# Row tiles in place of zero-padded operands for the token-mix and low-rank products of a recurrent attention kernel on eight cores

## The chip, the cores and the metric

The program runs on the 8 cores of one Trainium2 chip. Each core does its own share and nothing is exchanged between them. The metric is the device time of the slowest core in microseconds (us); lower is better. Engines are named as in the profile: PE is TensorE's matmul, PEld its weight load, DVE is VectorE, ACT ScalarE, POOL GpSimd, SP SyncE, which issues the DMAs.

## What is computed

A layer norm, then a recurrent time mix (a delta-rule state S of 64 x 64 for each of 4 heads), multiplied by the SiLU of a small mixture of experts, plus the residual. x is 2 x 2048 x 256. Cut to what the change touches:

```python
x_last = shift(x);  dx = x_last - x
xm  = x + dx * x_miu
mix = jnp.tanh(xm @ x_A).reshape(Bn, Tn, 6, 32)
miu = lambdas + jnp.einsum('btgk,gkc->gbtc', mix, x_B)      # six products with K = 32
xd  = x[None] + dx[None] * miu
r_in, w_in, k_in, v_in, a_in, g_in = xd
w = -softplus(-(w_miu + jnp.tanh(w_in @ w_A) @ w_B)) - 0.5  # K = 64
k = k_in @ kW.T + jnp.tanh(k_in @ k_A) @ k_B                # K = 64
...                                                         # v, r, gate, a_gate
S = S * exp(w) + (S @ -k) outer (k * a_gate) + v outer kk;  y = S @ r
```

All matmuls are in float32.

## The kernel before

Each core gets 512 tokens of one sequence as its own and the 1536 ahead of them as history (zeros for cores whose history is shorter). It works in tiles of 256 tokens: tiles 0 to 5 are history, tiles 6 and 7 are its own. The program is a software pipeline of ten steps, written out by hand. In step s the front stage (mixes, projections, norms) works on tile s-1, the rec stage (Gram products at six levels l and the inverse of a triangular matrix, 64 tokens long) on tile s-2, and the chain stage (four chunks that pass the state on) on tile s-3. Expert work (`base`, `lora`, `diff`, `down`) is put in between. Each engine has an instruction stream of its own and runs it in order; semaphores join them. So the order of the calls in `tile(step)` of an engine is the order on that engine.

The places that matter here, with the lines of the profile:

- `miu(pair)` (L412) multiplies `mixt`, the tanh of the mixes, with `w["x_B"]`. Pair 0 gives the mixes of w and k (k = 0 into PSUM bank FA, k = 1 into FB_), pair 1 those of a and v, pair 2 (own tiles only, steps 7 and 8) those of r and g. Each mix has 32 rows, at partitions `X_ROWS = (0, 64, 32, 96, 0, 64)`. The weight tile is 128 rows tall and zero outside its 32 rows, so each product runs over all 128. A mix is two products (c = 0, 1) of 128 x 128 weights by 256 tokens. The code orders them k = 0 (c = 0, 1), then k = 1 (c = 0, 1), and signals `miu_mm` after each k.
- DVE's `mixed(k)` (L1441, two instructions for each k) waits for that signal and reads the bank; `mixed_sum` (L1448) and POOL's `mixed` (L1266) make xd from it.
- `wk_B()` (L440, L442) multiplies `h_wk` with w_B (upper 64 rows) into FB_ and with k_B (lower 64) onto the sum in FA, zero-padded in the same way, and signals `wk_B_mm`. ACT's `kraw_` (L1001, L1002) and `sig_` (L987) wait for that; so does POOL's `mixed(4)` in the own steps.
- On PE, `miu(1)` stands between `inv_x(1)` (L557) and `inv_off(1)` (L568); behind these come `sa(1)` (L630), `level(3)` (L546), and `inv_x(2)` (L557), which waits for DVE's `add_off(1)` (L1623). DVE does `mixed(2)`, `mixed(3)`, `mixed_sum(2)`, `add_off(1)` in this order.
- `wk_B` stands between `inv_off(3)` and `inc(2)` (L655). `inc(2)` waits for ACT's `sa_out(2)` (L1077), which stands on ACT behind `pack_gram(4)` (L1046).
- `keep_clock(n)` (L306) are products without use that keep PE busy.
- In step 8 `miu(0)` is split: its first half stands ahead of `level(0)`, its second behind `sa(0)`.

At the start POOL zeroes w["x_B"] (128 x 1536) and w["wk_B"] (128 x 512), then the big buffers (L1378), and SP waits for the zeroed weights before it loads into them. DVE zeroes `mixt` too.

Of the kernel before, what the change touches and what calls it, by code (L numbers as in the profile page):

```python
# [79 lines left out]
def program(nc, x, par, weights, consts, out):  # L80
    ctx = ExitStack()
    with ctx:
# [31 lines left out]
        spread_zeroed = ctx.enter_context(nc.semaphore("spread_weights_zeroed"))  # L114
        zeroed_late = ctx.enter_context(nc.semaphore("big_buffers_zeroed"))

        w = {k: sb("w_" + k, list(v.shape)) for k, v in weights.items() if k not in ("x_B", "wk_B")}

        w["x_B"] = sb("w_x_B", [128, 6, C])
        w["wk_B"] = sb("w_wk_B", [128, 2, C])  # L120
# [130 lines left out]
        def parts(k):  # L251

            if k == "x_B":
                return [(w[k][row:row + 32, i, :], weights[k][i]) for i, row in enumerate(X_ROWS)]
            if k == "wk_B":
                return [(w[k][64 * i:64 * i + 64, i, :], weights[k][i]) for i in range(2)]
            return [(w[k][:], weights[k]) if k in w else (cst[k][:], consts[k])]
# [5 lines left out]
        NZ = 5  # L263
# [28 lines left out]
        def _(pe):  # L292
# [103 lines left out]
            def miu(pair, halves=(0, 1)):  # L396
                if pair == 0:
                    wait(pe, "mixt_done", 1)
                    wait(pe, "v_done", 0)
                    wait(pe, "bkt_done", 0)  # L400
                    wait(pe, "mixf_done", 4)
                elif pair == 1:
                    wait(pe, "mx_0_done", 2)
                    wait(pe, "mx_1_done", 2)
                else:
                    wait(pe, "mixf_done", 4)
                    wait(pe, "bonus_done", 0)
                    wait(pe, "gate_done", 0)
                    pe.wait_ge(S("y1_read"), 1)
                for k in halves:  # L410
                    for c in range(2):
                        last = mm((OWN_BANKS if pair == 2 else (FA, FB_))[k][:, c * 256:(c + 1) * 256],  # L412
                                  w["x_B"][:, 2 * pair + k, c * 128:(c + 1) * 128], mixt[:, pair // 2, :], start=True, stop=True)
                    last.then_inc(S("miu_own_mm" if pair == 2 else "miu_mm"), 1)
# [21 lines left out]
            def wk_B():  # L436
                wait(pe, "hwk_done", 1)
                wait(pe, "ha_done", 1)
                for c in range(2):
                    mm(FB_[:, c * 256:(c + 1) * 256], w["wk_B"][:, 0, c * 128:(c + 1) * 128], h_wk[:], start=True, stop=True)  # L440
                for c in range(2):
                    last = mm(FA[:, c * 256:(c + 1) * 256], w["wk_B"][:, 1, c * 128:(c + 1) * 128], h_wk[:], start=False, stop=True,  # L442
                              skip_group_check=True)
                last.then_inc(S("wk_B_mm"), 1)
# [331 lines left out]
            def tile(step):  # L776
# [59 lines left out]
                if own_r_:  # L836
                    of_front(lambda: miu(0, (0,)))
                elif step == 2:
                    keep_clock(4, w["oW"])
# [3 lines left out]
                of_front(lambda: miu(0, (1,) if own_r_ else (0, 1)))  # L843
# [414 lines left out]
        def _(pool):  # L1258
# [116 lines left out]
            for k in ("x_B", "wk_B"):  # L1375
                nc.gpsimd.memset(w[k][:], 0.0).then_inc(spread_zeroed, 1)
# [7 lines left out]
        def _(dve):  # L1384
# [468 lines left out]
            v.memset(mixt[:], 0.0).then_inc(zeroed, 1)  # L1853
# [5 lines left out]
        def _(sp):  # L1859
            def load(i):  # L1860
                for k in GROUPS[i]:
                    if k in ("x_B", "wk_B"):
                        sp.wait_ge(spread_zeroed, 1 if k == "x_B" else 2)
                    for dst, src in parts(k):
                        sp.dma_start(dst, src).then_inc(loaded_by[i], 16)
# [109 lines left out]
```

## Time and profile before

| | |
|---|---|
| three timed runs | 448.3, 450.15, 450.96 us; median 450.15 |
| profiled execution | span 446.0 us on its slowest core (core 2); the cores lie between 440.0 and 446.0. It has no separate time of its own: the median of the timed runs lies 4.15 us above its span |
| PE busy | 403.9 us (91%) |
| DVE / ACT / POOL busy | 300.4 / 221.7 / 174.5 us |
| chain of work that ended last | PE 66%, DVE 18%, ACT 9%, issue 5% of the span |

The chain is the path of waits followed back from the last instruction: where PE has a piece in it, PE was not waiting then. Each float32 matmul of the program is two MATMUL records and two LDWEIGHTS records in the trace, called passes here; so x8 in a row for L412 is four products. Times within the span are counted from its start.

### The profile page before, as it was taken

What the parts mean: (1) busy time and instruction counts of PE and PEld (TensorE: products, weight loads), DVE (VectorE), ACT (ScalarE), POOL (GpSimd) and SP (SyncE); (2) the same over time, 40 slices, a digit from 0 to 9 for tenths busy, and PEclk for the clock granted to TensorE, in tenths of its full rate; (3) what the DMA queues carried; (4) which work ended last, traced back from release to release, by engine and by line L of the source; (5) the groups of instructions that cost most, each with busy time, mean ns of one, the idle gap of its engine ahead of it and who ended that gap; (6) DMA issues with size and microseconds to landing.
All of it is one profiled execution on the core that took longest, in us unless ns stands there. A gap on an engine that the chain in (4) does not pass through costs nothing.

```text
span 446.0 us, 14854 instructions; the slowest of 8 cores (440.0 to 446.0 us)
## 1 busy us (share of the span) xinstructions
PE 403.9 (91%) x6384; PEld 327.6 (73%) x6384; DVE 300.4 (67%) x604; ACT 221.7 (50%) x521; POOL 174.5 (39%) x223
## 2 busy tenths in 40 slices
PE   5998698989879999999999978997899997999996
PEld 4876566777767788778878766885677886878884
DVE  5667976696776666957694778475884566444476
ACT  2175436844682478347645774456234544325433
POOL 9203432265133433551474256501575115344031
PEclk9998998999899999999999999999999998999999
DMA  5980010000000000000000000000000000000001
GB/s 127 272 280 0 1 27 1 1 4 3 1 1 1 4 3 1 3 3 3 2 2 4 3 1 3 1 4 2 0 3 3 1 1 1 2 3 3 1 14 36
DMA packets 6417, 9.28 MB, mean 21 GB/s; under 512 B 1680, under 2 KB 4432, under 8 KB 6096
## 3 DMA queue, kind: packets, MB, share of 16 engines
q1 hardware_dynamic: 6352, 8.33, 6.7%
q8 instruction: 51, 0.84, 0.8%
q14 instruction: 14, 0.11, 0.1%
HBM read 7.80 MB, written 0.52 MB: 19 GB/s over the span
## 4 chain that ended last, share of the span: by engine, by line
PE 66%; DVE 18%; ACT 9%; issue 5%; DMA 1%; POOL 0%; DVEq 0%; POOLq 0%; ACTq 0%
PE ps L546 9%; PE ps L412 6%; PE ps L611 4%; PE ps L464 4%; PE ps L433 3%; PE ps L351 3%; PE ps L630 3%; PE ps L306 3%; PE ps L622 3%; DVE gm L1578 3%; DVE gm L1582 3%; PE ps L568 3%; DVE ar L1594 2%; DVE mtmp L1441 2%; PE ps L557 2%
## 5 line engine op out<-in xcount | busy, mean ns | idle before, releaser
L1286 POOL TENSOR_TENSOR bk<-bk,tot 128x256 f32<-128x256 f32 x96 | 93.1, 990 | 144.4 <-PE ps L546 144.4
L1046 ACT ACTIVATE gl<-gm 32x128 f32<-32x128 f32 x160 | 49.4, 309 | 83.7 <-DVE gm L1582 54.9
L1594 DVE TENSOR_TENSOR ar<-ar,tot 128x512 f32<-128x512 f32 (+1 forms) x48 | 44.3, 923 | 59.0 <-PE ps L546 58.4
L546 PE MATMUL ps<-ar,bk 128*64 128x64 f32 (+1 forms) x1536 | 66.8, 240 | 10.5 <-DVE gm L1578 4.7
L546 PEld LDWEIGHTS ps<-ar,bk 128*64 128x64 f32 x1536 | 59.5, 139 | 17.5 <-issue 9.2
L1314 POOL TENSOR_TENSOR bk<-kh,rootd 128x512 f32<-128x512 f32 x8 | 10.1, 1265 | 84.0 <-DVE kh L1531 84.0
L412 PE MATMUL ps<-mixt,w_x_B 128*128 128x256 f32 x144 | 37.0, 400 | 4.7 <-ACT mixt L970 4.4
L1441 DVE SCALAR_TENSOR_TENSOR mtmp<-ps,prm,dx 128x256 f32<-128x256 f32 x72 | 30.7, 478 | 13.4 <-PE ps L412 12.8
L412 PEld LDWEIGHTS ps<-mixt,w_x_B 128*128 128x128 f32 x144 | 27.3, 198 | 9.2 <-issue 4.6
L1582 DVE COPY_PREDICATED gm<-c_mask_g,ps 128x512 f32<-128x512 int32 x36 | 32.6, 905 | 0.0
L611 PE MATMUL ps<-state,ar 128*64 128x64 f32 x320 | 27.1, 228 | 3.1 <-DVE state L1633 3.0
L611 PEld LDWEIGHTS ps<-state,ar 128*64 128x64 f32 x320 | 21.6, 137 | 10.0 <-issue 5.0
L1072 ACT ACTIVATE pp<-ps 64x256 f32<-64x256 f32 x32 | 12.0, 375 | 26.6 <-PE ps L622 26.5
L1077 ACT ACTIVATE zb<-ps 64x256 f32<-64x256 f32 x32 | 12.1, 378 | 24.5 <-PE ps L630 24.2
L955 ACT ACTIVATE relu<-ps,prm 128x256 f32<-128x256 f32 x32 | 13.4, 471 | 20.3 <-PE ps L358 20.1
L630 PE MATMUL ps<-pp,tinvT 64*64 64x64 f32 x256 | 21.6, 224 | 1.4 <-ACT pp L1072 1.4
L622 PE MATMUL ps<-zb,gm 64*64 64x64 f32 x256 | 21.8, 226 | 0.0
L630 PEld LDWEIGHTS ps<-pp,tinvT 64*64 64x64 f32 x256 | 17.2, 134 | 6.0 <-issue 3.5
L557 PE MATMUL ps<-tinv,gl 32*32 32x32 f32 x1024 | 14.7, 194 | 6.1 <-ACT gl L1046 5.5
L1578 DVE COPY_PREDICATED gm<-c_mask_g,ps 128x1024 f32<-128x1024 int32 x12 | 19.9, 1655 | 0.0
L1291 POOL TENSOR_TENSOR dec<-state,tot_chunk 128x128 f32<-128x128 f32 x31 | 13.7, 442 | 15.5 <-DVE state L1633 15.5
L1266 POOL TENSOR_TENSOR xd<-mtmp,xnc 128x512 f32<-128x512 f32 x12 | 16.2, 1354 | 8.3 <-DVE mtmp L1441 8.3
(190 smaller groups left out, 854.0 us busy)
## 6 DMA issues: line engine op xcount, KB each, us to landing
x_in<-x SPq DMA_DIRECT2D x6, 256.0 KB, 5.2
w_wi<-w_wi_dram SPq DMA_DIRECT2D x1, 1024.0 KB, 8.8
w_wo<-w_wo_dram SPq DMA_DIRECT2D x1, 1024.0 KB, 11.8
x_own<-x SPq DMA_DIRECT2D x2, 256.0 KB, 6.4
w_lora_B<-w_lora_B_dram SPq DMA_DIRECT2D x1, 512.0 KB, 9.6
out<-xmt SPq DMA_DIRECT2D x4, 128.0 KB, 1.8
w_kW<-w_kW_dram SPq DMA_DIRECT2D x1, 256.0 KB, 4.3
w_vW<-w_vW_dram SPq DMA_DIRECT2D x1, 256.0 KB, 5.7
```

The costliest lines, as they stand in the source:

```text
L412: last = mm((OWN_BANKS if pair == 2 else (FA, FB_))[k][:, c * 256:(c + 1) * 256], w["x_B"][:, 2 * pair + k, c * 128:(c + 1) * 128], mixt[: ...
L546: last = mm(dst, bk[:, g, c, j, k, :], rhs, start=True, stop=True)
L557: last = mm(CB[o:o + 32, col:col + 32], gl[l % 2][o:o + 32, g, c, :], left(tinv[o:o + 32, g, c, :, :], 1 << l), start=True, stop=True)
L611: last = mm(bank[rows:rows + 64, col + h * N:col + (h + 1) * N], ar[steps["chain"] % 2][:, h % 2, a, g, h // 2, j * STEPS:(j + 1) * STEPS] ...
L622: last = mm(CH[o:o + 64, h * N:(h + 1) * N], gm[steps["chain"] % 2][v_rows:v_rows + 64, 1 - j, g, h // 2, h % 2, 0, :], z[v_rows:v_rows + ...
L630: last = mm(CH[o:o + 64, h * N:(h + 1) * N], tinvT[steps["chain"] % 2][o:o + 64, g, h // 2, h % 2, :], pp[o:o + 64, g, h * N:(h + 1) * N], ...
L1046: A(gl[l % 2][o:o + 32, :, :, :].rearrange("p g c (q n m) -> p (g c q) n m", q=2, m=m), right(gm[steps["rec"] % 2][o:o + 32, b, :, :, :, 0 ...
L1286: tt(v, v, d, ALU.mult).then_inc(S(f"bk{k}_scaled"), 1)
L1441: run(v.scalar_tensor_tensor(mtmp[:, k % 4, c, :], (OWN_BANKS if k >= 4 else (FA, FB_))[k % 2][:, c * 256:(c + 1) * 256], prm[:, P_LAM + 2 ...
L1578: run(v.copy_predicated(dst, msk.to_broadcast([128, 32, HALF // m, m]), src), "g_stored")
L1582: run(v.copy_predicated(dst, msk.to_broadcast([128, 16, HALF // m, m]), src), "g_stored")
L1594: run(v.tensor_tensor(a, a, tv.unsqueeze(1).unsqueeze(3).to_broadcast([128, 2 * queries, 4 * n, m]), ALU.mult), "ar_scaled")
```

## The change

The products use only the rows that hold something: 32 for a mix, 64 for w_B and k_B. The weight tiles keep their places (x_B) or are packed one under the other (wk_B: 128 x 256 in place of 128 x 2 x 256). The loops are turned inside out, so that neighbouring products lie in different rows of the array and write different banks: c outside, k inside. The memsets of the two weight tiles and of `mixt`, and SP's waits for them, are gone; wk_B is loaded by one DMA in place of two. In step 8 `miu(0)` is no longer split and stands whole ahead of `level(0)`.

```diff
-            def miu(pair, halves=(0, 1)):
+            def miu(pair):
...
-                for k in halves:
-                    for c in range(2):
+                for c in range(2):
+                    for k in range(2):
+                        r = slice(X_ROWS[2 * pair + k], X_ROWS[2 * pair + k] + 32)
                         last = mm((OWN_BANKS if pair == 2 else (FA, FB_))[k][:, c * 256:(c + 1) * 256],
-                                  w["x_B"][:, 2 * pair + k, c * 128:(c + 1) * 128], mixt[:, pair // 2, :], start=True, stop=True)
-                    last.then_inc(S("miu_own_mm" if pair == 2 else "miu_mm"), 1)
+                                  w["x_B"][r, 2 * pair + k, c * 128:(c + 1) * 128], mixt[r, pair // 2, :], start=True, stop=True)
+                        if c == 1:
+                            last.then_inc(S("miu_own_mm" if pair == 2 else "miu_mm"), 1)
...
                 for c in range(2):
-                    mm(FB_[:, c * 256:(c + 1) * 256], w["wk_B"][:, 0, c * 128:(c + 1) * 128], h_wk[:], start=True, stop=True)
-                for c in range(2):
-                    last = mm(FA[:, c * 256:(c + 1) * 256], w["wk_B"][:, 1, c * 128:(c + 1) * 128], h_wk[:], start=False, stop=True,
-                              skip_group_check=True)
+                    mm(FB_[:, c * 256:(c + 1) * 256], w["wk_B"][0:64, c * 128:(c + 1) * 128], h_wk[0:64, :], start=True, stop=True)
+                    last = mm(FA[:, c * 256:(c + 1) * 256], w["wk_B"][64:128, c * 128:(c + 1) * 128], h_wk[64:128, :],
+                              start=False, stop=True, skip_group_check=True)
...
                 if own_r_:
-                    of_front(lambda: miu(0, (0,)))
+                    of_front(lambda: miu(0))
...
                 experts(base)
-                of_front(lambda: miu(0, (1,) if own_r_ else (0, 1)))
+                if not own_r_:
+                    of_front(lambda: miu(0))
                 inc(0)
...
-            for k in ("x_B", "wk_B"):
-                nc.gpsimd.memset(w[k][:], 0.0).then_inc(spread_zeroed, 1)
...
-            v.memset(mixt[:], 0.0).then_inc(zeroed, 1)
```

Only PE's order moves. The first place is `wk_B` with what stands around it, in every step from 3 to 8. PE before (L568 is `inv_off(3)`, L440 and L442 are `wk_B`, L655 is `inc(2)`, L546 `level(5)`):

```order
L630 MATMUL ps<-pp,tinvT 64x64 x4
L568 MATMUL ps<-xb,turned 32x32 x16
L440 MATMUL ps<-h_wk,w_wk_B 128x256 x2
L442 MATMUL ps<-h_wk,w_wk_B 128x256 x2
L655 MATMUL ps<-zb,bkt 64x64 x4
L546 MATMUL ps<-ar,bk 64x64 x16
```

PE after, the same place (lines are three or so lower: L438 and L439 are the two products of `wk_B`, L652 is `inc(2)`):

```order
L627 MATMUL ps<-pp,tinvT 64x64 x4
L565 MATMUL ps<-xb,turned 32x32 x16
L438 MATMUL ps<-h_wk,w_wk_B 128x256
L439 MATMUL ps<-h_wk,w_wk_B 128x256
L438 MATMUL ps<-h_wk,w_wk_B 128x256
L439 MATMUL ps<-h_wk,w_wk_B 128x256
L652 MATMUL ps<-zb,bkt 64x64 x4
```

The four products stay where they were; they now alternate between the two banks. In `miu` the order within the four changes in the same way, and its row (x4 of one line) looks the same before and after. The second place is the start of step 8 on PE, before (L412 is `miu(0)`, L546 `level(0)` and `level(1)`, L630 `sa(0)`, L655 `inc(0)`, L306 `keep_clock(2)`):

```order
L501 MATMUL ps<-rr,bk 64x64 x32
L412 MATMUL ps<-mixt,w_x_B 128x256 x2
L546 MATMUL ps<-ar,bk 64x128 x16
L630 MATMUL ps<-pp,tinvT 64x64 x4
L412 MATMUL ps<-mixt,w_x_B 128x256 x2
L655 MATMUL ps<-zb,bkt 64x64 x4
L306 MATMUL ps<-w_oW 128x256 x2
L546 MATMUL ps<-ar,bk 64x128 x16
```

And after (L409 is `miu(0)`, L543 the levels, L302 `keep_clock(2)`):

```order
L498 MATMUL ps<-rr,bk 64x64 x32
L409 MATMUL ps<-mixt,w_x_B 128x256 x4
L543 MATMUL ps<-ar,bk 64x128 x16
L627 MATMUL ps<-pp,tinvT 64x64 x4
L652 MATMUL ps<-zb,bkt 64x64 x4
L302 MATMUL ps<-w_oW 128x256 x2
L543 MATMUL ps<-ar,bk 64x128 x16
```

The second half of `miu(0)` has moved from behind `sa(0)` to the place of the first half; nothing else has.

## Rows read from the trace of the kernel before

**Rows 1.** The page: span, and each engine's busy time, share, instructions.
```profile
span 446.0 us, 14854 instructions; the slowest of 8 cores (440.0 to 446.0 us)
PE 403.9 (91%) x6384; PEld 327.6 (73%) x6384; DVE 300.4 (67%) x604; ACT 221.7 (50%) x521; POOL 174.5 (39%) x223
```
**Rows 2.** The view of the cores: span and mean granted TensorE clock.
```profile
core 1: 440.0 us, clock 0.988
core 2: 446.0 us, clock 0.973
```
**Rows 3.** Page, costliest groups: count | busy us, mean ns | idle before, releaser.
```profile
L412 PE MATMUL ps<-mixt,w_x_B 128*128 128x256 f32 x144 | 37.0, 400 | 4.7 <-ACT mixt L970 4.4
...
L412 PEld LDWEIGHTS ps<-mixt,w_x_B 128*128 128x128 f32 x144 | 27.3, 198 | 9.2 <-issue 4.6
```
**Rows 4.** Timeline of step 5, products in two column halves: start, us, instruction.
```profile
191.96 0.38 PE L423 MATMUL ps<-xd,w_w_A 128*64 128x256 f32 x1
191.97 0.38 PE L423 MATMUL ps<-xd,w_k_A 128*64 128x256 f32 x1
```
**Rows 5.** The chain in order of time: start, us, piece (steps 1, 5, 9).
```profile
15.03 1.73 PE ps L412 x8
...
185.56 1.92 PE ps L412 x8
...
362.61 1.09 PE ps L501 x64
```
**Rows 6.** Timeline of step 5 behind `miu(1)`, DVE and PE.
```profile
186.66 1.74 DVE L1441 SCALAR_TENSOR_TENSOR mtmp<-ps,prm,dx 128x256 f32<-128x256 f32 x4
188.92 0.28 DVE L1623 TENSOR_TENSOR tinv<-tinv,ps 128x128 f32<-128x128 f32 x1
189.49 0.45 PE L557 MATMUL ps<-tinv,gl 32*32 32x32 f32 x32
```
**Rows 7.** The chain in step 5 around `miu(0)`.
```profile
176.01 1.92 PE ps L351 x8
177.94 0.88 PE ps L412 x4
...
178.84 0.95 DVE mtmp L1441 x3
```
**Rows 8.** Timeline of step 5 behind `wk_B`, ACT and PE.
```profile
199.02 1.30 ACT L1046 ACTIVATE gl<-gm 32x128 f32<-32x128 f32 x4 [2.25 <-DVE gm L1582]
200.34 0.38 ACT L1077 ACTIVATE zb<-ps 64x256 f32<-64x256 f32 x1
...
200.78 0.45 PE L655 MATMUL ps<-zb,bkt 128*64 128x64 f32 x8
```
**Rows 9.** Timeline of steps 1 and 2, ACT around the end of `wk_B`.
```profile
25.41 0.85 ACT L925 ACTIVATE rstd<-mv,eps 128x2 f32<-128x2 f32 x4
27.14 0.60 ACT L1001 ACTIVATE xm<-ps 128x512 f32<-128x512 f32 x1 [0.88 <-PE ps L442]
...
69.39 0.60 ACT L1001 ACTIVATE xm<-ps 128x512 f32<-128x512 f32 x1 [0.52 <-PE ps L442]
```
**Rows 10.** Timeline of steps 7 and 8, PE.
```profile
274.17 1.99 PE L412 MATMUL ps<-mixt,w_x_B 128*128 128x256 f32 x8
287.16 1.97 PE L474 MATMUL ps<-xd,w_rW 128*128 128x256 f32 x8 [0.21 <-POOL xd L1266]
...
315.29 2.05 PE L546 MATMUL ps<-ar,bk 128*64 128x128 f32 x32 [0.72 <-DVE gm L1578]
```
**Rows 11.** Stretches of step 2: length, busy us of PE, PEld, DVE, ACT, POOL, then PEclk.
```profile
50.00:54.00 4.00, 1.28 (x47) 1.17 (x50) 3.93 (x7) 1.48 (x5) 1.54 (x3) 1.00 0.00 0
54.00:58.00 4.00, 4.00 (x64) 3.06 (x63) 2.17 (x6) 1.82 (x6) 1.67 (x2) 0.57 0.00 0
```
**Rows 12.** Timeline, `miu(1)` of step 2; DVE at the start.
```profile
54.40 3.47 PE L412 MATMUL ps<-mixt,w_x_B 128*128 128x256 f32 x8
...
6.56 2.62 DVE L1412 TENSOR_SCALAR xn<-x_in,mv,rstd 128x256 f32<-128x256 f32 x2
```

More of the change, by code:

```diff
@@ L113, in program @@
         zeroed = ctx.enter_context(nc.semaphore("buffers_zeroed"))
-        spread_zeroed = ctx.enter_context(nc.semaphore("spread_weights_zeroed"))
         zeroed_late = ctx.enter_context(nc.semaphore("big_buffers_zeroed"))
-        w = {k: sb("w_" + k, list(v.shape)) for k, v in weights.items() if k not in ("x_B", "wk_B")}
+        w = {k: sb("w_" + k, list(v.shape)) for k, v in weights.items() if k != "x_B"}
         w["x_B"] = sb("w_x_B", [128, 6, C])
-        w["wk_B"] = sb("w_wk_B", [128, 2, C])
         cst = {k: sb("c_" + k, list(v.shape), v.dtype) for k, v in consts.items()}
@@ L254, in parts @@
                 return [(w[k][row:row + 32, i, :], weights[k][i]) for i, row in enumerate(X_ROWS)]
-            if k == "wk_B":
-                return [(w[k][64 * i:64 * i + 64, i, :], weights[k][i]) for i in range(2)]
             return [(w[k][:], weights[k]) if k in w else (cst[k][:], consts[k])]
@@ L262, in program @@
         ZEROED_LATE = (*gm, state, *tinvT, *ar)
-        NZ = 5
+        NZ = 4
         block = ctx.enter_context(nc.Block())
@@ L1861, in load @@
                 for k in GROUPS[i]:
-                    if k in ("x_B", "wk_B"):
-                        sp.wait_ge(spread_zeroed, 1 if k == "x_B" else 2)
                     for dst, src in parts(k):
@@ L1917 @@
     x_b = a["attn_x_B"][MIX_ORDER]
-    wk_b = np.stack([a["attn_w_B"], a["attn_k_B"]])
+    wk_b = np.concatenate([a["attn_w_B"], a["attn_k_B"]], 0)
     weights = {
```

## The prediction

> **What bounds the kernel now.** I read the page first, then the cores [rows 2]. PE is busy for 403.9 of 446.0 us [rows 1], so PE looks like the bound, and L412 (`miu`) alone has 37.0 us of it [rows 3]. But busy time says only how much could go. What goes is decided by what each product is followed by, so next I read the chain in order of time, then the timeline of one typical step (step 5, 174 to 216 us), and asked of every PE piece behind a changed product: had PE waited before it, and how long had its input been there? Work on the chain swings between PE and DVE with ACT several times in each step, and the changed products stand near the turns. That, and not the 91%, decides.
>
> **What one product costs.** Between neighbours of the same shape a group of 8 passes takes 1.73 us [rows 5], which is 0.216 us for each pass. Between 32 x 32 products it takes 1.92 us [rows 5]: a change of tile size costs 0.19 us, in and out together. Weight loads (198 ns each) [rows 3] lie below the passes.
>
> **What it costs after.** No row shows 32-row tiles with 128 columns, so I bound it. Nearest above in size: two matmuls in different column halves start 7 ns apart and run together for 0.38 us [rows 4]. Nearest in kind: L501 uses four tiles, two in rows and two in columns, into two banks; its 64 passes take 1.09 us, 17 ns each [rows 5], though one pass over 64 tokens takes 0.216 x 64/256 = 0.054 us. That is over three at a time, which column halves alone can't give, so rows do overlap when the banks differ. So I take pairs of passes at 0.216 us: 4 pairs, 0.87 us, in place of 1.73; the group saves 0.86 us. The other bound is no saving, if the weight loads of the two tiles come one after the other: 8 x 0.198 = 1.58 us, a saving of 0.15. L501's loads evidently didn't, so I take the first. The Trainium skill (TensorE: Matmul & The Clock Gate, Part 3) says the same of row groups, that matmuls in distinct ones run concurrently.
>
> There are 16 groups of `miu(0)` and `miu(1)`, 2 of `miu(2)` and 8 of `wk_B` (8 front tiles, 2 of them own): 26 x 0.86 = 22 us less for PE, if all of it came through.
>
> One thing doesn't get earlier at all. k = 0 used to be ready after its own 4 passes; now it is ready after 4 pairs, the same moment. Only k = 1 comes 0.86 us sooner. And DVE needs 1.74 us for the four instructions that read the two banks [rows 6], 0.87 for each k, so it reaches k = 1 just when that used to arrive. So DVE's side of every `miu` stays as it is: the saving is PE's alone, and counts only where PE is next to be late.
>
> **Where it comes through, place by place.**
>
> - *`miu(0)`*, all steps. Behind it the chain is DVE's: L412 k = 0, then DVE mtmp at 178.84 [rows 7]. Gain 0. In steps 4, 5 and 6 `base` (L351) stands right ahead, the same tile shape so far; now the size changes, and k = 0 comes later by that 0.19 us. Loss 3 x 0.19 = 0.6. In step 8 the whole group takes as long as the first half did (0.88), so `level(0)` is not later; the gap where the second half stood goes to waiting, since DVE's mask copy L1578 already makes `level(1)` wait 0.72 us [rows 10].
> - *`miu(1)`*. The chain has it in full, 1.92 us [rows 5], and PE work follows. But two pieces later comes `inv_x(2)` at 189.49, and DVE's L1623, which it needs, ends at 188.92 + 0.28 = 189.20 [rows 6]. With the hand-over of about 0.06, PE can gain 0.22 us there, and waits out the other 0.64. In steps 4 to 6: + 3 x 0.22 = 0.7, which just pays the loss above. In steps 3, 7 and 8 PE waits there for DVE already or nearly so: 0 to 0.1. In step 2 the clock was at half when `miu(1)` ran, 3.47 us [rows 12], and k = 1 arrived late for DVE; there I take 0.4. In step 1 it is DVE-bound again, and the filler behind it gives back what DVE leaves.
> - *`wk_B`*. Chain again, but `inc(2)` follows. It starts at 200.78, and its input, ACT's L1077, ends at 200.34 + 0.38 = 200.72 [rows 8]; that stands behind ACT's packing (L1046, 199.02, 1.30), which hangs on `level(4)`, ahead of `wk_B`. A faster `wk_B` finds that door shut: 0 in steps 3 to 8. Steps 1 and 2 have no chain stage. In step 2 ACT sat 0.52 us idle before L1001 waiting for `wk_B` [rows 9]: + 0.5. In step 1 ACT is free at 25.41 + 0.85 = 26.26 and starts L1001 at 27.14 [rows 9]; less the 0.19 for a change of size and what DVE's statistics slip, + 0.7.
> - *`miu(2)`*, steps 7 and 8 (the first at 274.17) [rows 10]. Behind it come only `inv_off(2)`, `wk_A`, `kW` and `level(4)`, whose inputs DVE and POOL have finished well before. PE is the late one. + 0.86 each, 1.7. In step 7 POOL's xd for r, which waits for `wk_B_mm`, comes sooner too, and own_r's wait of 0.21 [rows 10] goes: + 0.2.
> - *Memsets, DMAs.* SP issued the weights one after another and PE found them loaded, so earlier issues bring nothing. The first xn (2.62 us for two, beside the memsets of POOL) [rows 12] may end 0.1 sooner; 1.3 at best, half of it, if both get clear of POOL.
>
> Sum: 0.1 + 0.7 (step 1) + 0.9 (step 2) + 0.1 (steps 3 to 6, - 0.6 + 0.7) + 1.1 (step 7) + 0.9 (step 8) = **3.8 us**, one sixth of the 22. Span 446.0 - 3.8 = 442.2. The median of the timed runs lies 4.15 above the span, so 450.15 - 3.8 = 446.35; I say **446.5 us**.
>
> **A rule against the change.** The trace shows 0.19 us for a change of tile size in and out. The Trainium skill's page TensorEngine Tiling (Array Packing), Key Properties, says that changing the tiling mode drains TensorE; the trace agrees. By it alone the 3 places behind `base` lose, as counted, and the other groups, which already have neighbours of other sizes, lose nothing.
>
> **The rivals.**
>
> - *More falls of the clock.* PE loses 22 us of work and the span only 3.8, so PE will stand still some 18 us more. PE had 1.28 us of work between 50 and 54 us, and then the granted clock was 0.57 on average to 58 [rows 11], that is at 1.2 GHz for most of it; `miu(1)` took 3.47 instead of 1.92 there, 1.5 us more. The cores tell the same: 6.0 us of span for 0.015 of mean clock [rows 2]. The new gaps ask for it at `level(1)` of step 8 (0.72 idle becomes about 1.5) and of step 7; in steps 4 to 6 PE keeps more than half of its work around every gap. One or two falls more on the slowest core give 448 to 449.5: within 0.5%. **Slower** needs four more, 6 us: 450.15 - 3.8 + 6 = 452.4.
> - *The products don't overlap*, or their loads don't. Then the groups keep 1.6 to 1.9 us, and k = 0 is now ready after six passes, not four, 0.43 us later for DVE in the 16 groups of `miu(0)` and `miu(1)`, behind which DVE is mostly the late one: 16 x 0.43 = 7 us slower, 457. L501 speaks against it. The same edit, with this one fact changed, ends on the other side.
> - *PE's busy time is the bound*: all 22 us come through, 428. The shut doors at `inv_x(2)` and `inc(2)` speak against it. The Trainium skill's tiling page gives up to 2x for a contraction of 64 or less, which for these groups would be this case.
>
> **How the numbers follow.** About 0.5% is what a measurement of this kernel can tell from no change, 2.25 us: faster is below 447.9, slower above 452.4. My sum with at most one fall more that is partly hidden: 0.60, from 444.5 to 447.9. Falls that eat it up to within 0.5%: 0.28. Falls beyond: 0.04. No overlap: 0.05. PE-bound: 0.03. Faster 0.63, same 0.28, slower 0.09. The range takes the first case with the startup's better bound (444.0) and two falls more (450.0).
>
> **What would show it.** Right: the L412 groups (L409 then) at about 1.06 us between 32 x 32 products, their count 144, PE busy down by about 20 us and its share to near 87%; DVE's mtmp no earlier behind `miu`; PE waiting 0.6 us for L1623 before `inv_x(2)` and 0.8 us for ACT's L1077 before `inc(2)` in steps 4 to 6, where before there was no wait; steps 4 to 6 as long as before; steps 7 and 8 shorter by about 1 us each. Wrong: groups at 1.9 us; steps 4 to 6 shorter by over 0.5 us each (then a door was not shut); or a granted clock lower on most cores.

## The result: 0.66% slower

The changed kernel takes 451.1 us (median of 20 runs, 449.3 to 477.7), the kernel before 448.6 us in the runs beside it. The ratio is 1.0066, with an interval of 1.0045 to 1.0088. I had forecast 446.5 us (444.0 to 450.0), so both sign and range were missed. The forecast took its start from the median of three runs, 450.15; from the 448.6 of the twenty its 3.8 us would have led to 444.8. Executions in which one die was disturbed are left out of ratios and of the table below.

The page of the profiled execution after the change, then two of its cores (span and mean granted clock), against [rows 1] and [rows 2]:

```profile
span 447.8 us, 14848 instructions; the slowest of 8 cores (438.7 to 447.8 us)
...
PE 394.2 (88%) x6384; PEld 316.2 (71%) x6384; DVE 300.7 (67%) x603; ACT 221.5 (49%) x521; POOL 174.5 (39%) x221
```
```profile
core 0: 447.8 us, clock 0.943
...
core 6: 438.7 us, clock 0.973
```

PE lost only 9.7 us of busy time, because other products now run at 1.2 GHz for longer. The clock is the news: before, the cores had 0.973 to 0.988, and now 0.943 to 0.973. The fastest core is faster than any in the profile before, and the slowest is slower than any.

The group of 8 passes, against [rows 3]; then the chain of core 0 in step 5 up to `miu(1)`, all at full clock (it falls at 185.8), against [rows 5] and [rows 7] (start, us, piece):

```profile
L409 PE MATMUL ps<-mixt,w_x_B 32*128 32x256 f32 x144 | 21.9, 422 | 5.0 <-ACT mixt L968 4.4
```
```profile
176.18 1.11 PE ps L409 x8
177.29 0.93 DVE mtmp L1437 x3
178.85 1.10 DVE xd L1444
...
184.27 1.06 PE ps L409 x8
```

The overlap is there: 1.06 us instead of 1.92, as worked out. The waits of PE in that step (core 0, 171 to 213 us) show the doors. At `inc(2)` it waits 0.8 us for zb, as forecast. But the 1.2 us wait stands at the first inverse product, before `miu(1)`, where it was 0.74 before. The wait forecast ahead of `inv_x(2)`, 0.6 us, is 0.5 on core 1, whose step 5 has no fall (last line):

```profile
PE ps L554 <- ACT gl L1044: 1.2, 1, 1.2
PE ps L652 <- ACT zb L1075: 0.8, 1, 0.8
...
PE ps L554 <- DVE tinv L1619: 0.5, 1, 0.5
```

Before the change no core's clock fell between 136 and 300 us. Now it falls there on every core. Core 0, before and after (length, PE busy, PEclk, DMA share, GB/s):

```profile
136.00:300.00 164.00, 156.83 (x2899) 1.00 0.01 3
136.00:300.00 164.00, 151.32 (x2836) 0.94 0.01 2
```

That is not the whole of it. A mean core of the profile has 37.6 us at 1.2 GHz, against 19.3 before. Of the 18.3 us more, 7.3 lie between 36 and 136 us (steps 2 and 3 and the start of step 4), 5.5 between 136 and 250, 4.3 between 250 and 300, and 1.2 elsewhere. The experiments below follow mainly the falls from 136 us on.

On core 3, `miu(1)` of step 5 stands just ahead of a fall: timeline, then stretches:

```profile
182.67 0.45 PE L554 MATMUL ps<-tinv,gl 32*32 32x32 f32 x32 [1.26 <-ACT gl L1044]
183.05 1.13 PE L409 MATMUL ps<-mixt,w_x_B 32*128 32x256 f32 x8
184.11 0.55 PE L565 MATMUL ps<-xb,turned 32*32 32x32 f32 x32
184.59 1.11 PE L627 MATMUL ps<-pp,tinvT 64*64 64x64 f32 x8
185.63 1.97 PE L543 MATMUL ps<-ar,bk 128*64 128x64 f32 x32
```
```profile
181.00:184.30 3.30, 2.04 (x76) 1.00 0.00 0
184.30:191.10 6.80, 6.80 (x142) 0.50 0.01 2
```

The same place of the kernel before (core 0):

```profile
183.30 0.45 PE L557 MATMUL ps<-tinv,gl 32*32 32x32 f32 x32 [0.74 <-ACT gl L1046]
183.68 2.00 PE L412 MATMUL ps<-mixt,w_x_B 128*128 128x256 f32 x8
185.60 0.46 PE L568 MATMUL ps<-xb,turned 32*32 32x32 f32 x32
185.99 0.68 PE L630 MATMUL ps<-pp,tinvT 64*64 64x64 f32 x8
186.59 1.15 PE L546 MATMUL ps<-ar,bk 128*64 128x64 f32 x32
```
```profile
181.45:184.75 3.30, 2.56 (x70) 1.00 0.00 0
184.75:191.55 6.80, 6.80 (x166) 1.00 0.02 5
```

PE was at work for 62% of the 3.3 us ahead of the fall, where it had 78% before. At 1.2 GHz the eight 64x64 passes then take 1.11 us instead of 0.68 and `level(3)` 1.97 instead of 1.15.

**All executions together.** Every timed run lists span and clock of its 8 cores, so one profile need not carry the argument. This table takes means over the executions of each kernel (before: 130 of them). "At 0.98" is where a straight line through all its cores' spans and clocks stands at clock 0.98: an estimate of what the kernel would take on a core with the clock of before. Ratios are to the runs of before on the same chip.

| kernel | clock | mean core, us | slowest core, us | at 0.98, us | ratio, interval |
|---|---|---|---|---|---|
| before | 0.981 | 442.7 | 446.4 | 443.0 | |
| after | 0.953 | 444.7 | 449.4 | 437.5 | 1.0066 (1.0045-1.0088) |
| e1 rows, old order | 0.950 | 445.9 | 449.7 | 437.7 | 1.0072 (1.0045-1.0099) |
| e2 half the tokens | 0.968 | 442.4 | 446.4 | 439.0 | 0.9998 (0.9973-1.0023) |
| e3 tiles of 64 | 0.969 | 442.6 | 447.3 | 439.7 | 1.0013 (0.9981-1.0045) |
| e4 miu(2), wk_B | 0.978 | 440.3 | 444.2 | 439.3 | 0.9948 (0.9912-0.9983) |
| e5 four held | 0.972 | 446.9 | 451.0 | 444.0 | 1.0107 (1.0064-1.0151) |
| e6 e4, held, step 7 | 0.980 | 444.7 | 447.9 | 444.8 | 1.0034 (1.0002-1.0066) |
| e7 order alone | 0.980 | 447.0 | 450.0 | 446.9 | 1.0087 (1.0052-1.0122) |
| e8 miu(0), miu(1) | 0.957 | 447.3 | 452.7 | 440.7 | 1.0165 (1.0122-1.0207) |
| e9 two held | 0.961 | 444.3 | 450.2 | 438.1 | 1.0072 (1.0038-1.0107) |
| e10 e4, held, step 8 | 0.980 | 442.6 | 446.1 | 442.5 | 0.9979 (0.9952-1.0007) |
| e11 and step 2 | 0.979 | 443.0 | 446.0 | 442.9 | 0.9976 (0.9959-0.9993) |
| e12 miu(1) padded | 0.970 | 443.9 | 447.9 | 441.1 | 1.0021 (0.9997-1.0046) |
| e13 miu(1) rows | 0.974 | 441.9 | 444.5 | 440.0 | 0.9961 (0.9932-0.9990) |
| e14 held twice | 0.971 | 443.5 | 447.6 | 440.5 | 1.0018 (0.9978-1.0059) |
| e15 e4, 32 rows | 0.979 | 440.1 | 442.9 | 439.9 | 0.9927 (0.9895-0.9959) |
| e16 e4, steps 1, 8 | 0.975 | 441.1 | 444.1 | 439.4 | 0.9943 (0.9911-0.9975) |
| e17 GpSimd waits | 0.953 | 443.9 | 448.9 | 434.6 | 1.0067 (1.0044-1.0089) |
| e18 miu(0) padded | 0.968 | 441.5 | 445.0 | 437.7 | 0.9975 (0.9944-1.0007) |

So at an equal clock the change is worth 5.5 us. That figure is the line's: of the changed kernel's 144 core spans (18 executions) only 5 have a clock of 0.975 or more, with 438.1 us on average, and the two lines differ in slope, so that at 0.972, where both kernels have cores (439.3 and 446.5 us), it is 7.2. By the lines the lower clock takes back 7.4: within the changed kernel a core loses 2.7 us per 0.01 of clock, and 0.027 of it is gone. That leaves the mean core 1.9 us longer. Falls hit some cores more than others, and the slowest sets the time: it stands 4.8 us above the mean instead of 3.7. 1.9 + 1.1 = 3.0 us, which is the whole result.

### The profile page after: what moved, and what is told of

It reads as the page before. It is cut to its first block, busy times and chain, and to the rows that moved or that the text cites. A ratio compares the mean times of both kernels' runs of the same rounds, so it can differ in the third digit from the quotient of the medians.

```text
span 447.8 us, 14848 instructions; the slowest of 8 cores (438.7 to 447.8 us)
## 1 busy us (share of the span) xinstructions
PE 394.2 (88%) x6384; PEld 316.2 (71%) x6384; DVE 300.7 (67%) x603; ACT 221.5 (49%) x521; POOL 174.5 (39%) x221
## 4 chain that ended last, share of the span: by engine, by line
PE 53%; DVE 15%; ACT 7%; issue 4%; POOL 0%; DVEq 0%
PE ps L543 10%; PE ps L608 4%; DVE gm L1574 3%; PE ps L347 3%; PE ps L619 3%; PE ps L409 3%; PE ps L627 3%; PE ps L431 3%; PE ps L461 3%; DVE mtmp L1437 2%; DVE ar L1590 2%; DVE gm L1578 2%; PE ps L373 2%; PE ps L652 2%; ACT gl L1044 2%
## 5 line engine op out<-in xcount | busy, mean ns | idle before, releaser
L1590 DVE TENSOR_TENSOR ar<-ar,tot 128x512 f32<-128x512 f32 (+1 forms) x48 | 43.4, 904 | 65.7 <-PE ps L543 65.6
L543 PE MATMUL ps<-ar,bk 128*64 128x64 f32 (+1 forms) x1536 | 74.4, 257 | 9.1 <-DVE gm L1574 5.2
L543 PEld LDWEIGHTS ps<-ar,bk 128*64 128x64 f32 x1536 | 66.8, 153 | 16.9 <-issue 9.3
L1437 DVE SCALAR_TENSOR_TENSOR mtmp<-ps,prm,dx 128x256 f32<-128x256 f32 x72 | 29.8, 476 | 12.6 <-PE ps L409 12.2
L409 PE MATMUL ps<-mixt,w_x_B 32*128 32x256 f32 x144 | 21.9, 422 | 5.0 <-ACT mixt L968 4.4
L627 PE MATMUL ps<-pp,tinvT 64*64 64x64 f32 x256 | 22.8, 232 | 1.4 <-ACT pp L1070 1.4
L627 PEld LDWEIGHTS ps<-pp,tinvT 64*64 64x64 f32 x256 | 18.2, 141 | 6.0 <-issue 3.5
L1289 POOL TENSOR_TENSOR dec<-state,tot_chunk 128x128 f32<-128x128 f32 x31 | 15.1, 487 | 15.5 <-DVE state L1629 15.5
L554 PEld LDWEIGHTS ps<-tinv,gl 32*32 32x32 f32 x1024 | 11.8, 112 | 12.9 <-DVE tinv L1606 5.1
L652 PE MATMUL ps<-zb,bkt 128*64 128x64 f32 x248 | 15.6, 243 | 6.0 <-ACT zb L1075 6.0
```

The costliest lines, as they stand in the source:

```text
L543: last = mm(dst, bk[:, g, c, j, k, :], rhs, start=True, stop=True)
L554: last = mm(CB[o:o + 32, col:col + 32], gl[l % 2][o:o + 32, g, c, :], left(tinv[o:o + 32, g, c, :, :], 1 << l), start=True, stop=True)
L627: last = mm(CH[o:o + 64, h * N:(h + 1) * N], tinvT[steps["chain"] % 2][o:o + 64, g, h // 2, h % 2, :], pp[o:o + 64, g, h * N:(h + 1) * N], ...
L652: last = mm(CH[r:r + 64, INC + c * N:INC + (c + 1) * N], bkt[:, g, j, c, r:r + 64], z[:, g, 1 - j, h * N:(h + 1) * N], start=True, stop=True)
L1437: run(v.scalar_tensor_tensor(mtmp[:, k % 4, c, :], (OWN_BANKS if k >= 4 else (FA, FB_))[k % 2][:, c * 256:(c + 1) * 256], prm[:, P_LAM + 2 ...
L1590: run(v.tensor_tensor(a, a, tv.unsqueeze(1).unsqueeze(3).to_broadcast([128, 2 * queries, 4 * n, m]), ALU.mult), "ar_scaled")
```

## The experiments

**Rows or pauses.** Theory A: the clock falls because the products use few rows of the array. Theory B: because TensorE has less to do and pauses more. Four kernels went first.

```
# e1: rows as in the change, order as before
for k in halves:
    r = slice(X_ROWS[2 * pair + k], X_ROWS[2 * pair + k] + 32)
    for c in range(2):
        last = mm(..., w["x_B"][r, ...], mixt[r, pair // 2, :], ...)
```


> The products of the mixes read 32 rows and those of wk_B 64, as in the changed kernel, but they keep the order of before (both passes of k = 0, then both of k = 1), so that neighbours stand in the same rows and nothing overlaps. TensorE's work then takes as long as before (a group of 8 passes near 1.8 us), and its pauses are no longer than before. Theory A (the clock falls because these products use few rows of the array): falls of the granted clock between 136 and 300 us on several cores, as in the changed kernel, mean clock 0.94 to 0.97, time 1.007 to 1.02 of before, since the overlap that paid for part of it is gone. Theory B (the clock falls because overlap leaves TensorE idle for longer): clock 0.97 to 0.99 and no fall between 136 and 300 us, time 0.997 to 1.003.

Ratio 1.0072, clock 0.950. By its expectation that is A, but the timeline shows that the premise was false (core 0, step 5):

```profile
184.01 0.45 PE L558 MATMUL ps<-tinv,gl 32*32 32x32 f32 x32 [1.24 <-ACT gl L1047]
184.39 1.14 PE L413 MATMUL ps<-mixt,w_x_B 32*128 32x256 f32 x8
```

The 8 passes overlap in the old order too (1.14 us, and PE busy 396.1 us). In that trace the signals of k = 0 and of k = 1 are carried by the last two of the 8 passes to start, 14 ns apart. In the program k = 0's last pass is the fourth, so passes of k = 1 started ahead of it. So the rows alone do the work of the change, the alternation nothing, and this run tells A from B not at all.

```
# e2: 128 rows, alternated, half the columns
n = 256 if first else 128
mm(bank[:, c * 256:c * 256 + n], w["x_B"][:, ...], mixt[:, pair // 2, 0:n], ...)
```


> The operands are padded as before and fill 128 rows, the passes of k alternate, and each pass takes 128 tokens in place of 256 (after the first tile of each kind): half of the tokens of the mixes and of wk_B is left out. A group of 8 passes then takes near 0.9 to 1.1 us, so TensorE has about as little work and as long pauses as in the changed kernel, but with all rows in use. Theory A (few rows): clock as before, 0.97 to 0.99, no or hardly a fall between 136 and 300 us, time 0.985 to 0.996. Theory B (pauses): clock 0.94 to 0.97 with falls between 136 and 300 us on several cores, time 1.002 to 1.012.

```
# e3: as the change, in tiles of 64 rows, zeros kept inside them
r = slice(X_ROWS[2 * pair + k] // 64 * 64, X_ROWS[2 * pair + k] // 64 * 64 + 64)
```


> The changed kernel with row tiles of 64 in place of 32 for the mixes: each product keeps the zeros of the other product of its pair of row quarters (64 rows read, 32 of them zero), the two of a pair stand in different halves of the array and alternate. Overlap, TensorE's busy time and its pauses should be those of the changed kernel (a group near 0.9 to 1.1 us). Theory A (few rows): the falls between 136 and 300 us are gone or rare, clock 0.965 to 0.985, time 0.99 to 0.998. Theory B (pauses): clock 0.94 to 0.97 and time 1.003 to 1.01, as in the changed kernel.

These two do tell. e2 leaves out half of the tokens of these products. PE's busy time, page of each, is like that of the changed kernel, or less:

```profile
PE 391.2 (88%) x6384; PEld 322.1 (72%) x6384; DVE 300.6 (68%) x604; ACT 221.7 (50%) x521; POOL 176.8 (40%) x223
...
L414 PE MATMUL ps<-mixt,w_x_B 128*128 128x128 f32 (+1 forms) x144 | 24.4, 316 | 4.8 <-ACT mixt L974 4.4
```
```profile
PE 392.7 (87%) x6384; PEld 314.2 (70%) x6384; DVE 301.6 (67%) x604; ACT 221.5 (49%) x521; POOL 176.5 (39%) x223
```

Their clocks are 0.968 and 0.969. Before has 0.981 and after 0.953. Their times, 0.9998 and 1.0013, lie between the ranges given for A and for B, so both theories hold in part. With all rows in use, less work alone costs about 0.013 of clock. Going from 64 to 32 rows at equal work and overlap (e3 against after) costs 0.016.

The place says it more sharply. Step 5 takes 41.85 us in e3 as after the change, with the same wait and the same overlap (core 0):

```profile
180.94 0.46 PE L558 MATMUL ps<-tinv,gl 32*32 32x32 f32 x32 [1.25 <-ACT gl L1048]
181.32 1.13 PE L413 MATMUL ps<-mixt,w_x_B 64*128 64x256 f32 x8
```

Yet between 136 and 250 us no fall begins on any core of e3 or e2. After the change one does on six cores, in e1 on all eight.

```
# e4: miu(2) and wk_B alternated in tiles of 64; miu(0), miu(1) as before
if pair == 2:
    for c in range(2):
        for k in halves:
            r = slice(64 * k, 64 * k + 64)
```


> Only the two products of the own tiles' mixes (miu(2)) and those of wk_B are alternated, in row tiles of 64; those of miu(0) and miu(1) stay padded to 128 rows and in the order of before. By the doors found in the traces the gain in steps 1, 2, 7 and 8 (about 3 us) is kept. Theory A (few rows): clock as before, 0.97 to 0.99, time 0.992 to 0.997. Theory B (pauses): wk_B's shorter work in steps 3 to 8 brings part of the falls, clock 0.96 to 0.98, time 0.998 to 1.004.

0.9948, as A had it: the parts that gain keep the clock.

```
# e7: order only, all operands padded
for c in range(2):
    for k in halves: ... w["x_B"][:, ...], mixt[:, pair // 2, :]
```


> Only the order changes: the passes of the two products of each pair alternate and step 8's miu(0) is not split, with all operands padded to 128 rows as before, so nothing can overlap (a group of 8 passes near 1.73 to 1.8 us). It is the control for the order. k = 0 comes one pass later (0.43 us), k = 1 as before. Expected: clock as before, 0.97 to 0.99, no fall between 136 and 300 us under either theory; time 1.000 to 1.006. If the order were what cost the changed kernel its time, this would be 1.006 to 1.01.

Clock 0.980 as before, time 1.0087 (0.0027 above what I had expected): k = 0 comes 0.43 us later, and step 5, from mix to mix, takes 42.12 us instead of 41.72. So VectorE's start behind `miu` is on the path nearly one for one. By its expectation 1.0087 would mean that the order is what costs the changed kernel its time. It isn't: the clock here is that of before, with overlap the alternation doesn't make k = 0 late, and e1, which keeps the old order, is as slow as the change.

```
# e8: miu(0), miu(1) in tiles of 32 as in the change; miu(2), wk_B as before
```


> The complement of the run with only miu(2) and wk_B in tiles: miu(0) and miu(1) alternate in row tiles of 32 as in the changed kernel, miu(2) and wk_B stay padded and in the order of before. Theory A (few rows cost the clock, and these two groups bring hardly any gain): falls between 136 and 300 us as in the changed kernel, clock 0.95 to 0.97, time 1.005 to 1.015. Theory B (the falls come with less work of TensorE altogether, half of which is now left): fewer falls, clock 0.965 to 0.98, time 1.000 to 1.004.

1.0165 at clock 0.957: A, and a little slower than it had. These two groups carry the loss and bring little.

**Filling the wait.** If the falls cost the time, full products inside the wait ahead of `inv_x(1)` should bring it back.

```
+ if front and rec:
+     wait(pe, "mx_0_done", 2); wait(pe, "mx_1_done", 2)
+     hold(4, FA[:, 0:256])      # e5; 2 in e9 and e14
  of_rec(lambda: inv_x(1))
```


> The changed kernel, and four more products over 128 rows and 256 columns (of the output weights with themselves, into a bank that is then free and is overwritten) in each of steps 2 to 8 ahead of inv_x(1), where TensorE of the changed kernel waits 1.25 us for ScalarE's gl (trace after, core 3, 182.67) and where the falls at 139.9, 184.3 and 228.7 of that core begin. Four at 0.22 us each lie in that wait. If the falls of the clock are what made the changed kernel slow: most falls between 136 and 300 us disappear, clock 0.965 to 0.98, time 0.992 to 1.000. If something else made it slow (for instance later bonus, base or gram work behind the groups): the falls may go, but the time stays at 1.004 to 1.010, or rises by the products' own time, 0.9 us a step at most (1.02).

The clock came back to 0.972, but I had counted one pass for each product where there are two:

```profile
178.80 1.99 PE L307 MATMUL ps<-w_oW 128*128 128x256 f32 x8
180.73 0.45 PE L558 MATMUL ps<-tinv,gl 32*32 32x32 f32 x32
```

They ran past the wait (0.6 to 0.7 us a step), and the time is the second case of its expectation. The run says nothing on the falls' price.

> The run with four products held ahead of inv_x(1) again, with two. In its trace one such product is two passes and four take 1.99 us in place of the 0.9 that its expectation counted: they ran past the wait of 1.25 us, and its steps 5 and 6 were 42.45 and 41.89 us against 41.85 and 41.3 of undisturbed steps of the changed kernel. Two take about 1.1 us and end inside the wait. If the falls are what made the changed kernel slow: step 5 41.8 to 41.9 us, hardly a fall between 136 and 300 us, clock 0.965 to 0.98, time 0.994 to 1.002. If it was not the falls: time 1.004 to 1.010 although they are gone.

In steps 4 to 6 this went as hoped: on core 0 steps 5 and 6 are 41.86 and 41.28 us, without a fall. But in step 7, where PE waits 1.3 us for mixt ahead of `miu(0)`, five cores now fell for 20 us (stretch of core 0, 260 to 280 us):

```profile
260.00:280.00 20.00, 19.05 (x265) 0.52 0.01 2
```

That step took 50.9 us instead of 44.5, and the time is 1.0072. The falls moved.

```
# e14: e9, and in miu(0), ahead of the wait for mixt:
+ if steps["front_own"] == 0: hold(2, FA[:, 0:256])
```


> The changed kernel with two products held ahead of inv_x(1) in steps 2 to 8, and two more in step 7 ahead of miu(0), where TensorE waits 1.3 us for mixt and where the step's long low stretch (20 us on five cores) began in the run without them. If the falls are all that the changed kernel loses by: hardly any low clock between 136 and 300 us, steps 5, 6, 7 at 41.85, 41.3 and 44.5 us, time 0.992 to 0.998. If the falls only move: low stretches elsewhere in step 7 or 8, time 1.000 to 1.008.

Only one of 8 cores still fell for long in step 7. 1.0018 (0.9978 to 1.0059), clock 0.971: better than the changed kernel by half a per cent, though the two intervals overlap. Falls in steps 2 to 4 and 8 stayed, and step 7 was 45.5 us instead of 44.5, for its two products didn't fill the wait. They stand behind it, since the wait for the second half of `mixt` (`mixf_done`), which ends last, is still ahead of them (core 0):

```profile
255.96 1.10 PE L307 MATMUL ps<-w_oW 128*128 128x256 f32 x4 [1.32 <-ACT mixt L978]
```

This points to the clock as what the change loses by. These products buy back only part of it.

**The second loss.** Steps without a fall can be added up edit by edit. Step 5, mix to mix: before 41.71, with miu(2) and wk_B 41.69, after 41.85.

```
# e12: the change with miu(1) alone padded, k outside
# e13: before with miu(1) alone reading its 32 rows
```


> The changed kernel with miu(1) alone padded to 128 rows and in the order of before; miu(0) and miu(2) stay alternated in tiles of 32 rows, wk_B in tiles of 64. The falls in steps 4 to 6 of the changed kernel begin where inv_x(1) (32x32 products), a wait of 1.25 us and miu(1) stand together. If it is the few rows in that place: the falls between 136 and 300 us there go (fewer than 30 us of low clock over all cores, against 78), time 0.996 to 1.001. If the rows of all groups count alike: falls stay, about 50 to 80 us, time 1.003 to 1.008.

> The kernel before with one edit: the products of miu(1) read only their own 32 rows. Order, number of passes and columns are as before, nothing alternates or overlaps, TensorE's work and pauses are unchanged but for the tile-size changes (0.09 us each). If few rows at that place make the clock fall: low clock in steps 4 to 6 on several cores (20 to 80 us summed over the cores between 136 and 240 us, where before has none), time 1.002 to 1.010. If the falls need more than that (all groups in small tiles, or overlap): none there, time 0.999 to 1.003.

Place: with `miu(1)` padded, no core falls between 136 and 250 us (the 31 us of low clock are all in step 7). With `miu(1)` alone in 32 rows, seven cores fall once near 142 us and the eighth at 184, so few rows in `miu(1)`, with the overlap that they bring, do it. Yet e13 is faster, 0.9961: its group overlaps too, step 5 is 41.36, and one fall costs less than the steps gain. I had not expected that, having expected no overlap. The time of e12, 1.0021, lies between the two ranges given.

Size: `miu(1)` gives 0.35 us. And `miu(0)` costs 0.46, for e12 has 42.13 (core 1, mix of step 5 and of step 6), where e4, below it, has 41.67:

```profile
164.49 1.03 PE L389 MATMUL ps<-xm,w_x_A 128*128 128x256 f32 x4
206.62 1.03 PE L389 MATMUL ps<-xm,w_x_A 128*128 128x256 f32 x4
```
```profile
167.90 1.03 PE L389 MATMUL ps<-xm,w_x_A 128*128 128x256 f32 x4
209.57 1.03 PE L389 MATMUL ps<-xm,w_x_A 128*128 128x256 f32 x4
```

Little of it is the tile size: VectorE's addition starts 7.78 us after the mix instead of 7.66. The rest stands in the timelines of VectorE and GpSimd in step 5 on core 0, before the change and after it (the mixes start at 171.05 and 171.07):

```profile
178.71 0.68 DVE L1448 TENSOR_TENSOR xd<-mtmp,xnc 128x512 f32<-128x512 f32 x1
179.30 1.89 POOL L1286 TENSOR_TENSOR bk<-bk,tot 128x256 f32<-128x256 f32 x2 [2.49 <-PE ps L546]
```
```profile
178.85 1.10 DVE L1444 TENSOR_TENSOR xd<-mtmp,xnc 128x512 f32<-128x512 f32 x1
178.67 1.88 POOL L1284 TENSOR_TENSOR bk<-bk,tot 128x256 f32<-128x256 f32 x2 [1.83 <-PE ps L543]
```

A shorter `miu(0)` ends `level(1)` earlier. That releases GpSimd's bk 0.63 us earlier, beside VectorE's addition instead of behind it, and the addition takes 1.10 us instead of 0.68. The Trainium skill (GPSIMD Engine Reference, Specifications) says that GpSimd shares its SBUF interfaces with VectorE and contends with VectorE instructions that have two inputs in SBUF. The trace agrees: this addition has two.

```
# e17: the change, and on GpSimd
+ if front and rec: wait(pool, "xd_0_done", 1)
  scale(1)
```


> The changed kernel with one more wait: in the steps that have both, GpSimd starts bk's second scaling only when VectorE's first addition of xd is done. TensorE's instructions are those of the changed kernel. If the two running at once is what makes the addition long: it takes 0.68 us again in place of 1.09, GpSimd's bk starts near 8.4 us after the mix (7.6 in the changed kernel, 8.25 before), step 5 is 41.4 to 41.5 us in place of 41.85, and with 0.4 us back in each of steps 2 to 8 the time is 0.997 to 1.003 if the clock falls as in the changed kernel. If the addition stays at 1.09 us, or bk becomes the late one: step 5 41.8 to 42.2 us, time 1.005 to 1.010.

Its step 5 (core 0, mix at 168.67):

```profile
176.45 0.68 DVE L1446 TENSOR_TENSOR xd<-mtmp,xnc 128x512 f32<-128x512 f32 x1
177.21 2.02 POOL L1284 TENSOR_TENSOR bk<-bk,tot 128x256 f32<-128x256 f32 x2 [2.77 <-DVE xd L1446]
```

The addition is 0.68 again and the step 41.39 us: the collision is shown, 0.46 us a step. At equal clock this kernel is at 434.6 us, 8.3 under before, the best of all, though by a line with only 3 of its 88 core spans at 0.975 or more. Its time is still 1.0067, the changed kernel's. That sits above the range the first case had given, though the mechanism was right, for its clock is 0.953 and its slowest core 5.0 us above its mean.

Its falls lie elsewhere, though, and that bears on theory B. The wait ahead of `inv_x(1)` has shrunk with the addition (core 0), and no core falls between 136 and 250 us:

```profile
180.65 0.45 PE L554 MATMUL ps<-tinv,gl 32*32 32x32 f32 x32 [0.17 <-ACT gl L1044]
```

So few rows alone don't do it there. With `miu(1)` in 32 rows and a wait of 1.2 us the eight cores have 44 and 62 us of low clock between 136 and 250 (after, e1); with 0.7 to 0.8 us 27 and 11 (e13, e18); with 0.2 none (e17). With a wait of 1.2 us and 64 or 128 rows no fall begins there (e3, e12). Rows and wait act together, and the collision had lengthened the wait from 0.74. What e17 still lacks of clock lies mainly between 36 and 136 us (17.5 of its 38.3 us of low clock a core) and between 250 and 300 (9.8).

> The changed kernel with miu(0) alone padded to 128 rows and in the order of before (step 8's split included); miu(1) and miu(2) alternate in tiles of 32 rows, wk_B in tiles of 64. From the parts measured by themselves: step 5 41.35 us (miu(1) gives 0.35, wk_B nothing), step 7 44.5, step 1 21.0, the addition of xd 0.68 us. Of low clock some 20 to 30 us over all cores near 141 us, as with miu(1)'s rows alone. Time 0.987 to 0.993 of before. If the parts do not add up, because shorter steps bring the falls of the changed kernel back: 0.996 to 1.004.

Without a fall step 5 is 41.38 and step 7 44.55 us, so the parts add up. But 0.9975 is its second case: clock 0.968, with falls in steps 2 to 4 on most cores. Of low clock between 136 and 300 us it had only 20 us over all cores, as expected. What is above the kernel before lies in steps 2 to 4 (11.9 us a core between 36 and 136, against 9.8) and in step 8 (9.9 after 300 us, against 6.5), for which the expectation had nothing.

**A version that gains.** In e4 every core falls at 299 to 305 us, where PE waits 3.1 us for mixt in step 8.

```
# e6: e4 and 12 held products in step 7's miu(0), before its wait for mixt
# e10: e4 and 6 of them, in step 8's; e11: e10, keep_clock(8) for (4) in step 2
```


> The version with only miu(2) and wk_B alternated in row tiles of 64 (0.995 of before), and 12 products over 128 rows into a bank that is then free, in step 7 only, ahead of miu(0), where TensorE waits 3.1 us for mixt and where nearly every core's clock falls for 3.4 us or longer at 299 to 308 us. 12 at 0.22 us each are 2.6 us, inside the wait. If a fall there costs about 1.5 us: time 0.989 to 0.993 of before, no fall between 296 and 310 us. If step 7 is bound elsewhere while the clock is low: 0.994 to 0.996, as without them. If the products run past the wait: 0.997 or more.

Wrong step and a pass miscounted: step 7 grew from 44.54 to 49.42 us.

> The run with held products in step 7 again, with six of them and in step 8. It had them in the wrong step: its step 7 was 49.42 us against 44.54 and no wait stood there; the 3.1 us wait for mixt at 304.5 us is that of step 8. Six products of two passes are 2.6 us, inside that wait. The traces so far show each fall of 3.4 us in a step to cost 1.6 us (step 4 43.6, 45.2 and 46.9 us with none, one and two). The version without them falls there on every core. If the fall is gone and nothing takes its place: time 0.990 to 0.993 of before. If the low stretch only starts later: 0.994 to 0.997.

> As the run with six products held in step 8, and four more of the clock-keeping products in step 2 (eight in place of four), where TensorE waits 2.2 us for bk at 40.9 us and where the clock of every core falls at 38 to 43 us: 4 at 0.43 are 1.7 us, inside the wait. If a fall there costs 1.6 us and goes: 0.986 to 0.990 of before. If the low stretch moves to the next pause: as the run without them, 0.990 to 0.996.

Both missed. In all three kernels the held products stand behind the wait and not in it, as in step 7 of e14. Step 8 of e10, core 0:

```profile
299.61 4.51 PE L311 MATMUL ps<-w_oW 128*128 128x256 f32 x12 [3.06 <-ACT mixt L984]
```

So the fall at 300 to 303 us stayed in e10, step 8 grew by over a microsecond, and what filling that wait would bring wasn't tested. The wait of step 2 was filled in e11 (0.48 us of 2.20 are left). There the fall moved from 40 to 45 or later and got longer (10 us on six cores). So a filled pause can shift a fall, as in e9.

```
# e15: e4 with miu(2) in its 32 rows: r = slice(X_ROWS[4 + k], X_ROWS[4 + k] + 32)
# e16: e4, and miu(0), miu(1) alternated in tiles of 64 in steps 1 and 8
```


> The version with only miu(2) and wk_B alternated, with miu(2) in row tiles of 32 in place of 64. Only steps 7 and 8 can differ. If fewer rows cost the clock: more low clock after 251 us than with 64 rows (where step 7 had none on any core), step 7 over 44.54 us on several cores, time 0.995 to 1.001. If 32 and 64 rows are alike: step 7 44.5 us on all cores, time 0.992 to 0.998, a repeat of that version.

> The version with only miu(2) and wk_B alternated, and miu(0) and miu(1) alternated too in row tiles of 64, in steps 1 and 8 only; in steps 2 to 7 they stay padded and in the order of before. Steps 2 to 7 should be those of that version. Step 1 was 20.8 us with them in tiles and 21.2 without, the part after step 8's mix 143.1 in the changed kernel against 144.1 to 146: 0.4 us and up to 1 us less, time 0.991 to 0.996. If small tiles in step 8 bring further falls there: 0.995 to 1.002.

e15 is the best kernel of the study: 0.9927 (0.9895 to 0.9959), 445.0 us against 448.5. Two of its cores:

```profile
core 2: 444.6 us, clock 0.969
...
core 4: 438.8 us, clock 0.984
```

Step 7 is 44.5 us on all its cores. So 32 rows are harmless where PE is busy around them, and e15 and e4 are one kernel within their intervals. e16 gains step 1 (20.8 us) and no more.

## Why the prediction was wrong

- *The products overlap, 0.86 us a group.* Right: 1.06 us. "k = 0 is ready at the same moment" also held. That the alternation matters didn't: e1 does without.
- *The doors.* `wk_B` gives nothing in steps 3 to 8: right, 41.69 against 41.71. Step 1, 0.7: right, 0.73 in e4. `miu(2)` with own_r, 1.1 in step 7: right, 45.66 to 44.54. Step 8, 0.9: about 0.7 (from its mix to the end 143.2 us instead of 143.9, on cores with one fall there). `miu(1)`, 0.22: measured 0.35.
- *"`miu(0)`: the size changes, loss 0.19."* Too small, the first step that failed: 0.46. I counted what PE does and what VectorE waits for, and didn't ask what the shorter group would release. GpSimd's bk came onto VectorE's addition. The change of tile size, all that I had priced, costs next to nothing: with the collision gone (e17) step 5 is 41.39 us, with `miu(0)` padded (e18) 41.38.
- *The sum.* At equal clock the change gives 5.5 us by the lines; I said 3.8. Better than forecast, and not what decided.
- *"One or two falls more", "slower needs four more", chance 0.04.* This is the step that failed and turned the sign. The price was about right (1.6 us a fall where it stood alone: step 4 of e4 has 43.60, 45.2 and 46.86 us with none, one and two). The count was not: 0.027 of clock is 24 us more at 1.2 GHz on a mean core (2 x 0.027 x 443), seven falls like the one I had priced. They cost 7.4 us and not 11, probably since many run on into stretches in which PE waits anyway; no run separates that. I took the new gaps for small and wrote that "in steps 4 to 6 PE keeps more than half of its work around every gap". So it did, 62% in the stretch above, and it fell. What I took for the measure, time at work, isn't enough: 32-row products kept the clock worse than 64-row ones at the same busy time. And the wait ahead of `inv_x(1)`, which I didn't have, grew from 0.74 to about 1.25 us by the same collision; where it is 0.17 (e17), no core falls between 136 and 250 us. And a prediction for 8 cores has to ask for the slowest: the same falls, unevenly spread, cost 1.1 us on top.

## What to carry to other kernels

Before taking work off an engine whose clock follows its load, take the stretches where it is near a fall already, and count what the shorter, narrower products leave in them; keep padded operands there and tile where the neighbours are dense. Ask of each shortened piece whom its end releases, and whether that one shares anything with an engine on the path. Compare kernels by span at equal clock as well as by time, or the one effect hides the other, as in e17.

## What the runs showed of the hardware

- Row-tiled products in distinct rows overlap even when the program doesn't alternate them: 1.14 us for 8 passes in the order of before, the two last passes 14 ns apart. The Trainium skill (TensorE: Matmul & The Clock Gate, Part 3) says that matmuls start and end in program order. The trace of e1 differs: passes of k = 1 start ahead of k = 0's last. Whether the engine did that or got its instructions so, no run shows.
- The granted clock depends on more than TensorE's busy time: mean clock 0.953 with 32-row products and 0.969 with 64-row ones, at 394.2 and 392.7 us of busy time, the same overlap and the same wait.
- VectorE's addition of two SBUF operands (128x512) takes 0.68 us alone and 1.10 beside GpSimd's multiplication. The longer one can cost more than TensorE's shorter work gains.
- Still open: why a fall moves to another step when one is filled, and why e9's step 7 stayed low for 20 us. No run here separates the position of a pause from what stands before it.
